# A prologue rearranged: row normalisation on ScalarE, rests on GpSimd, all input loaded first, norms one turn later

## The chip, the cores and the metric

The kernel runs on one core of a Trainium2 chip. The metric is device time in microseconds (us) of one execution. Five engines work side by side: TensorE (PE), VectorE (DVE), ScalarE (ACT), GpSimd (POOL) and SyncE (SP), which issues nearly all DMAs. Each engine works through its own instructions in program order; only semaphores make one wait for another.

## What is computed

One pre-norm transformer layer in f32, B=4 batches of S=1024 tokens with D=128 features: sparse attention (each token keeps its 64 best keys by an index score), then an MLP.

```python
x = x + attn(layernorm(x)); x = x + ffn(layernorm(x))
# attn: qkv projections with rope on q and k, 16 heads of 8
dots = einsum('bthd,bsd->bths', iq, ik)             # 4 index heads of 64
index_scores = sum(relu(dots) * iw[..., None], axis=2)
masked = where(causal, -1e9, index_scores)
_, top_idx = top_k(masked, 64)                      # others get bias -1e30
logits = einsum('bhtd,bhsd->bhts', Q, K) / sqrt(8) + bias
out = softmax(logits) @ V @ wo.T
```

## The kernel before

The program has three blocks one behind the other, with a barrier between them: `project_and_select_first` (the prologue), `attend_all` and `finish_all`. Only the prologue is touched by the change.

The prologue handles the 8 half-batches ("groups" n = 0 to 7, 512 tokens each) in turns m = 0 to 8. In turn m the engines project group m and finish group m-1:

- SP loads x (`xs`, two buffers), stores the index operands of groups 2 to 7 (`store_index`, L439, from the single buffer `kept`) and the three bf16 parts of q and k (`store`, L432) to DRAM. `load_head_group` (L322) brings q and k back, in the layout that attention needs, for head groups 0 and 1 of batch 0: 24 DMAs, issued in turn m == FIRST = 2 (L469). `load` and `store` wait for their data in SP's queue, so all that is behind waits too.
- DVE: `moments` (L488) and `normalise` (L499) make xn; `rope` (L516) multiplies q and k by cos and sin; `rest_of` (L509) and `take_peaks` (L525).
- POOL: `rstd_of` (L660, a power of four numbers a row), `rotate` (L671), `low` (L667), `combine` (L260) of index scores.
- ACT: `turned`, `keep_index` (L595), `values`, `high`, `middle`, `square`, `keep_positive` (L235).
- PE: `index_phase` (L726), `last_key`, `turn` (a transpose), `head_phase` (L755) of group m-1, `norms` (L767).

`keep_index` fills `kept`, which has one buffer, so it waits until the store of the group before has landed:

```python
if n >= 3:
    act.wait_ge(s_st[1], 16 * (n - 2))
```

Between these steps stands the selection for batch 0, cut into 24 chunks of scores and 32 rounds of top-k. A chunk is two dot products on PE (`dots`, L216), relu and weights on ACT, sums on POOL. PE's next chunk waits for the relu of the last (one PSUM buffer, L228). A round (`select`, L299) finds and strikes the 8 best of two row tiles on DVE; it takes 8 rounds a pair, and pairs 0 to 3 are 128+256, 384+512, 640+768 and 896+1024 wide. `plan_first` (L126) gives every chunk and every round a slot; a turn has four slots (`fill(m, 0)` to `fill(m, 3)`), from turn FIRST on. Engines can't leave this order: on DVE, rounds behind a `rope` wait for its projections.

Of the kernel before, what the change touches and what calls it, by code (L numbers as in the profile page):

```python
# [122 lines left out]
FIRST = 2  # L123


def plan_first():  # L126
    slots = SLOTS * (GROUPS * B + 1 - FIRST)
    start = windows(0.05, 0.90)
    chunks_at = [[] for _ in range(slots)]
    for c, aim in enumerate(chunk_times(start, 0.0)):  # L130
        chunks_at[max(1, min(slots - 1, int(aim * slots + 1)))].append(c)
    rounds_at = [[] for _ in range(slots)]
    for p in range(PAIRS):
        for r in range(ROUNDS):
            when = start[p] + (start[p + 1] - start[p]) * r / ROUNDS
            rounds_at[min(slots - 1, int(when * slots + 1))].append((p, r))
    return chunks_at, rounds_at
# [201 lines left out]
def project_and_select_first(nc, t, ident, identb, sel, v_all, iw_all, q_op, k_op, bound, s_init, s_qk):  # L339
# [3 lines left out]
    with ExitStack() as ctx:  # L343
# [20 lines left out]
        xs = sb("xs", [P, 2, NT, D], F32)  # L364
        stats = sb("stats", [P, NT, 6], F32)
        mv = sb("mv", [P, NT, 2], F32)
        var = sb("var", [P, NT], F32)
        rstd = sb("rstd", [P, NT], F32)
# [13 lines left out]
        s_x = [sem(f"x_loaded{h}") for h in range(2)]  # L382
        s_pow = sem("power_filled")
        s_var = sem("variances_ready")
# [43 lines left out]
        def _(sp):  # L428
            def load(n):
                sp.dma_start(xs[:, n % 2], t["x"][n // 2, n % 2]).then_inc(s_x[n % 2], 16)  # L430
# [48 lines left out]
        def _(dve):  # L479
# [8 lines left out]
            def moments(n):  # L488
                x = xs[:, n % 2]
                dve.wait_ge(s_x[n % 2], 16 * (n // 2) + 16)  # L490
                for j in range(NT):
                    chain.mark(nc.vector.bn_stats(stats[:, j], x[:, j]))
                chain.wait()
                for j in range(NT):
                    chain.mark(nc.vector.bn_aggr(mv[:, j], stats[:, j]))
                chain.wait()
                nc.vector.tensor_scalar(var[:], mv[:, :, 1], EPS, None, ALU.add).then_inc(s_var, 1)

            def normalise(n):  # L499

                dve.wait_ge(s_rstd, n + 1)
                if n:
                    dve.wait_ge(s_t, n)
                for j in range(NT):
                    last = nc.vector.tensor_scalar(xn[:, j], xs[:, n % 2, j], mv[:, j, 0:1], rstd[:, j:j + 1],
                                                   ALU.subtract, ALU.mult)
                last.then_inc(s_xn, 1)

            def rest_of(n, a):  # L509

                if n:
                    dve.wait_ge(s_lo, 2 * n)
                dve.wait_ge(s_hi, 2 * n + a + 1)
                nc.vector.tensor_tensor(rest[:, a], rot[:, a], parts[:, a, 0], ALU.subtract).then_inc(s_rest, 1)
# [16 lines left out]

            chain.link(nc.vector.memset(peak[:], 0.0))
            moments(0)
            normalise(0)
            for m in range(NA + 1):
                if m + 1 < NA:
                    moments(m + 1)
                if m == 0:

                    nc.vector.memset(q_op[:], 0.0).then_inc(s_init, 1)  # L540
                fill(m, 0)
                if m + 1 < NA:
# [12 lines left out]
                fill(m, 3)  # L555

            dve.wait_ge(s_peak, NA)
            nc.vector.tensor_reduce(peak2[:], peak[:].rearrange("p (a j h) -> p a h j", a=2, j=NT), AX.X,
                                    ALU.max).then_inc(s_pk, 1)
            dve.wait_ge(s_pt, 1)  # L560
# [3 lines left out]

            chain.link(nc.vector.memset(bound["row"][:], 0.0))
            chain.link(nc.vector.memset(bound["value"][:, 1:2], 0.5))
# [5 lines left out]

            dve.wait_ge(s_root, 1)
            chain.link(nc.vector.tensor_scalar(bound["value"][:, 3:4], bound["value"][:, 2:3], -1.01, None, ALU.mult))
            chain.link(nc.vector.tensor_scalar(bound["row"][:], bound["row"][:], bound["value"][:, 3:4], None, ALU.add))

        @block.scalar
        def _(act):
            def fill(m, q):
                if slot(m, q) is not None:  # L580
                    if slot(m, q) == 0:

                        act.wait_ge(s_v, 2 * FIRST)
                    for c in FIRST_CHUNKS[slot(m, q)]:
                        sel.keep_positive(act, 0, c)

# [40 lines left out]

            turned(0)
            for m in range(NA + 1):
                if m < NA:  # L630
# [21 lines left out]
        def _(pool):  # L652
            chain = Chain(pool, s_chp)

# [5 lines left out]
            def rstd_of(n):  # L660
                pool.wait_ge(s_var, n + 1)

                if n:
                    pool.wait_ge(s_xn, n)
                nc.gpsimd.tensor_tensor(rstd[:], var[:], power[:], ALU.pow).then_inc(s_rstd, 1)
# [16 lines left out]
            rstd_of(0)  # L682
            for m in range(NA + 1):
                if m + 1 < NA:
                    rstd_of(m + 1)
                if m == 0:


                    pool.wait_ge(s_rstd, 2)
                    nc.gpsimd.memset(k_op[:], 1.0).then_inc(s_init, 1)  # L690
                    pool.wait_ge(s_init, 2)
                fill(m, 0)
                fill(m, 1)
                if m:
                    rotate(m - 1, 0)
                    rotate(m - 1, 1)
                fill(m, 2)
# [9 lines left out]
        def _(pe):  # L707
# [72 lines left out]
            for m in range(NA + 1):  # L780
# [7 lines left out]
                fill(m, 1)  # L788
                if m:
                    head_phase(m - 1)  # L790
                fill(m, 2)
                if m:
                    if m == 1:
                        pe.wait_ge(s_tab, 64)
                    norms(m - 1)
                fill(m, 3)

# [822 lines left out]
```

## Time and profile before

| | us |
|---|---|
| median of 3 runs | 842.5 (838.86 to 847.21) |
| the profiled execution, its time | 840.95 |
| its span in the profile | 839.3 |
| prologue in it | 0 to 228.6 |
| PE busy over the span | 651.1 (78%) |
| DVE, ACT busy | 494.4, 494.9 (59%) |
| POOL busy | 308.7 (37%) |

The slices of the profile are a fortieth of the span, 21 us each. The first eleven are the prologue:

```profile
PE   4877507766177899887889897889988888969997
DVE  6438419999717598874758983859976000014442
```

PE is busy 5 tenths or less in the fifth and sixth, and DVE 9 tenths from the seventh to the tenth.

### The profile page before, as it was taken

How to read it: one execution, taken by the hardware profiler on the slowest of the kernel's cores; microseconds unless marked ns; L12 is line 12 of the kernel's file. 1: busy time of each engine (PE TensorE's matmuls, PEld its weight loads, DVE VectorE, ACT ScalarE, POOL GpSimd, SP SyncE). 2: the span in 40 equal slices, each digit the busy share in tenths (PEclk: the TensorE clock that was granted, in tenths of full speed). 3: DMA queues.
4: the chain of work that ended last, by engine and by line, in shares of the span. 5: the costliest groups of instructions: out<-in, count | busy, mean ns of one | idle time of the engine just before them, and what ended most of it. 6: DMA issues, size and time to landing. Idle time of an engine off the chain costs nothing. (4 is left out here: it accounts for less than half of the span.)

```text
span 839.3 us, 16330 instructions
## 1 busy us (share of the span) xinstructions
PE 651.1 (78%) x6116; PEld 265.2 (32%) x6116; DVE 494.4 (59%) x1187; ACT 494.9 (59%) x748; POOL 308.7 (37%) x393
## 2 busy tenths in 40 slices
PE   4877507766177899887889897889988888969997
PEld 2433202323022232232223233223223222335774
DVE  6438419999717598874758983859976000014442
ACT  2356406742155688666668776568867766834442
POOL 4236404642348774017858005868200000000000
PEclk9768557886678899987989999899989898978999
DMA  4112231224200111331021142010212311012211
GB/s 130 51 38 73 88 128 39 88 75 151 75 3 1 32 47 59 102 111 59 2 67 39 64 125 91 22 53 32 66 70 92 116 68 69 6 53 64 76 50 39
DMA packets 31711, 54.80 MB, mean 65 GB/s; under 512 B 2544, under 2 KB 21904, under 8 KB 28560
## 3 DMA queue, kind: packets, MB, share of 16 engines
q1 hardware_dynamic: 31056, 51.66, 19.0%
q0 software_dynamic: 576, 2.10, 0.7%
q8 instruction: 49, 0.80, 0.4%
q14 instruction: 30, 0.25, 0.1%
HBM read 38.51 MB, written 15.20 MB: 64 GB/s over the span
## 5 line engine op out<-in xcount | busy, mean ns | idle before, releaser
L1123 ACT ACTIVATE probs<-ps_s 128x1024 f32<-128x1024 f32 (+3 forms) x352 | 268.1, 817 | 69.3 <-PE ps_s L1008 68.5
L311 DVE MAX8 best<-index 128x8 f32<-128x256 f32 (+7 forms) x256 | 180.5, 746 | 38.5 <-DVEq L174 38.5
L314 DVE MATCH_REPLACE8 index<-best,index 128x256 f32<-128x256 f32 (+7 forms) x256 | 188.0, 742 | 0.0
L1024 PE MATMUL ps_o<-probs,v_op 128*32 128x512 f32 (+3 forms) x1536 | 172.9, 525 | 4.8 <-ACT out_t L1130 4.4
L998 PE MATMUL ps_s<-hidden_t,identb 64*64 64x512 bf16 (+3 forms) x1408 | 127.3, 360 | 44.4 <-ACT probs L1123 22.1
L231 PE MATMUL dots_ps<-idx 64*128 64x512 f32 (+3 forms) x384 | 102.0, 612 | 61.9 <-ACT relu L242 61.9
L1008 PE MATMUL ps_s<-q_op,k_op 51*64 51x512 bf16 (+3 forms) x1408 | 123.2, 347 | 0.0
L242 ACT ACTIVATE relu<-dots_ps 128x1024 f32<-128x1024 f32 (+3 forms) x96 | 78.3, 815 | 63.6 <-PE dots_ps L231 34.4
L290 POOL TENSOR_TENSOR index<-index,relu 128x512 f32<-128x512 f32 (+3 forms) x108 | 108.1, 1001 | 17.7 <-POOL relu L287 11.8
L1238 DVE RECIPROCAL recip<-ps_t 128x16 f32<-128x16 f32 x32 | 8.2, 256 | 149.0 <-PE ps_t L1039 149.0
L998 PEld LDWEIGHTS ps_s<-hidden_t,identb 64*64 64x64 bf16 x1408 | 41.8, 108 | 167.4 <-ACT probs L1123 90.5
L723 PE MATMUL psx<-xT,w 128*128 128x512 f32 x112 | 73.4, 799 | 1.4 <-ACT xT L593 1.4
L231 PEld LDWEIGHTS dots_ps<-idx 64*128 64x128 f32 x384 | 32.7, 208 | 112.3 <-ACT relu L242 97.5
L287 POOL TENSOR_SCALAR relu<-relu,iw_cur 128x512 f32<-128x512 f32 (+3 forms) x108 | 63.4, 587 | 3.9 <-POOLq L174 3.8
L1024 PEld LDWEIGHTS ps_o<-probs,v_op 128*32 128x32 f32 x1536 | 31.1, 110 | 68.9 <-issue 44.6
L1181 POOL COPY v_op<-v_all 128x512 f32 (+1 forms) x8 | 4.7, 610 | 127.6 <-PE ps_o L1024 127.5
L1008 PEld LDWEIGHTS ps_s<-q_op,k_op 51*64 51x64 bf16 x1408 | 43.4, 112 | 8.2 <-issue 1.9
L1186 POOL DMA_DIRECT2D attn_rows<-rows_out x4 | 2.5, 634 | 111.4 <-DVE rows_out L1241 111.4
L608 ACT CAST parts<-rot 128x512 bf16<-128x512 f32 x16 | 9.9, 618 | 47.7 <-POOL rot L678 47.3
L723 PEld LDWEIGHTS psx<-xT,w 128*128 128x128 f32 x112 | 25.8, 251 | 36.8 <-issue 34.8
L285 POOL TENSOR_SCALAR index<-relu,iw_cur 128x512 f32<-128x512 f32 (+3 forms) x36 | 21.1, 586 | 40.0 <-POOLq L174 39.8
L678 POOL TENSOR_TENSOR rot<-by_cos,by_sin 128x512 f32<-128x512 f32 x16 | 20.0, 1267 | 42.3 <-DVE by_sin L523 42.3
(93 smaller groups left out, 709.3 us busy)
## 6 DMA issues: line engine op xcount, KB each, us to landing
q_op<-q_parts SPq DMA_DIRECT2D x32, 192.0 KB
k_op<-k_parts SPq DMA_DIRECT2D x32, 192.0 KB
index_rows<-kept SPq DMA_DIRECT2D x6, 768.0 KB, 3.8
q_op<-q_parts SPq DMA_DIRECT2D x32, 128.0 KB
k_op<-k_parts SPq DMA_DIRECT2D x32, 128.0 KB
q_parts<-parts SPq DMA_DIRECT2D x8, 384.0 KB, 2.7
k_parts<-parts SPq DMA_DIRECT2D x8, 384.0 KB, 2.8
idx<-index_rows SPq DMA_DIRECT2D x6, 512.0 KB, 7.0
```

Of the source, the lines that this page charges most:

```text
L231: last = self.nc.tensor.matmul(self.dots_ps[:, e, 0:wd], self.idx[rows, d, P * i:P * (i + 1)], self.idx[rows, 2, c0:c0 + wd], start=True, ...
L242: self.nc.scalar.activation(self.relu[:, at:at + 2, 0:wd], self.dots_ps[:, :, 0:wd], ACT.Relu).then_inc(self.s_relu, 1)
L285: last = nc.gpsimd.tensor_scalar(dst, r, weight, 0.0, ALU.mult, ALU.add)
L287: chain.link(nc.gpsimd.tensor_scalar(r, r, weight, 0.0, ALU.mult, ALU.add))
L290: last = nc.gpsimd.tensor_tensor(dst, dst, r, ALU.add)
L311: chain.mark(nc.vector.max(self.best[:, e], scores))
L314: chain.mark(nc.vector.match_replace(scores, self.best[:, e], scores, TAKEN))
L723: nc.tensor.matmul(ps[:, bank], w[:, COL[name]:COL[name] + P], xT[:, n % 3], start=True, stop=True).then_inc(s_mm[phase], 1)
L998: nc.tensor.matmul(pair[out, e, 0:wd], identb[rows, rows], hidden_t[rows, j, t0:t0 + wd], start=True, stop=False)
L1008: last = nc.tensor.matmul(pair[out, e, 0:wd], k_op[part, r, 2 * p + e, P * j + rows.start:P * j + rows.stop], q_op[part, r, 2 * p + e, t0: ...
L1024: last = nc.tensor.matmul(ps_o[VW * hl:VW * (hl + 1), t0 - BANK * g:BANK], v_op[:, j, HL * hg + hl, :], probs[:, k % PB, hl, 0:wd], start= ...
L1123: nc.scalar.activation(probs[:, k % PB, 2 * p:2 * p + 2, 0:wd], pair_banks[(2 * k + p) % banks][:, :, 0:wd], ACT.Exp, scale=LOGIT_SCALE).t ...
```

## The change

- Loads: `xs` gets 8 buffers and all eight loads of x are issued at the start, without a wait.
- The 24 DMAs of `load_head_group` move from turn 2 to turn 5 (HEADS_FROM), behind the stores of group 4.
- `normalise` moves from DVE to ACT, as scale and shift; POOL makes both factors with four instructions in place of one; `moments` runs two groups ahead and `var` is POOL's.
- `rest_of` moves from DVE to POOL.
- The fill of `k_op` with ones moves from POOL to DVE (in turn 1); that of `q_op` to DVE's start.
- `norms` and `take_peaks` come one turn later.
- FIRST is 1 rather than 2, and rounds spread up to 1.25 of the turns: the last four of pair 3 run behind the last turn, between the small steps of the bound.

```diff
-FIRST = 2
+FIRST = 1
+HEADS_FROM = 5
+FIRST_END = 1.25
...
-    start = windows(0.05, 0.90)
+    start = windows(0.05, FIRST_END)
...
+            for n in range(2, NA):
+                load(n)
             for m in range(NA + 1):
-                if m + 2 < NA:
-
-                    sp.wait_ge(s_xn, m + 1)
-                    load(m + 2)
...
-                if m == FIRST:
-
-                    sp.wait_ge(s_st[0], 16 * 2 * FIRST)
+                if m == HEADS_FROM:
+
+                    sp.wait_ge(s_st[0], 16 * 2 * GROUPS)
...
             chain.link(nc.vector.memset(peak[:], 0.0))
+            nc.vector.memset(q_op[:], 0.0).then_inc(s_init, 1)
             moments(0)
-            normalise(0)
+            moments(1)
             for m in range(NA + 1):
-                if m + 1 < NA:
-                    moments(m + 1)
-                if m == 0:
-
-                    nc.vector.memset(q_op[:], 0.0).then_inc(s_init, 1)
+                if m + 2 < NA:
+                    moments(m + 2)
                 fill(m, 0)
-                if m + 1 < NA:
-                    normalise(m + 1)
                 fill(m, 1)
+                if m >= 2:
+                    take_peaks(m - 2)
                 if m:
                     if m == 1:
+                        nc.vector.memset(k_op[:], 1.0).then_inc(s_init, 1)
                         dve.wait_ge(s_tab, 64)
                     rope(m - 1, 0)
                     rope(m - 1, 1)
                 fill(m, 2)
-                if m:
-                    rest_of(m - 1, 0)
-                    rest_of(m - 1, 1)
-                    take_peaks(m - 1)
                 fill(m, 3)
...
+            def normalise(n):
+
+                act.wait_ge(s_rstd, n + 1)
+                if n:
+                    act.wait_ge(s_t, n)
+                for j in range(NT):
+                    last = nc.scalar.activation(xn[:, j], xs[:, n, j], ACT.Identity, bias=shift[:, n % 2, j:j + 1],
+                                                scale=rstd[:, n % 2, j:j + 1])
+                last.then_inc(s_xn, 1)
...
+                roots.link(nc.gpsimd.tensor_scalar(shift[:, e], mv[:, e, :, 0], -1.0, None, ALU.mult))
+                roots.link(nc.gpsimd.tensor_scalar(var[:, e], mv[:, e, :, 1], EPS, None, ALU.add))
+                roots.link(nc.gpsimd.tensor_tensor(rstd[:, e], var[:, e], power[:], ALU.pow))
+                nc.gpsimd.tensor_tensor(shift[:, e], shift[:, e], rstd[:, e], ALU.mult).then_inc(s_rstd, 1)
+
+            def rest_of(n, a):
```

SP's queue around the last of the 24 DMAs, before: behind them stand the load of x for group 5 and the index store of group 3.

```order
L333 DMA q_op<-q_parts 8x4096
L335 DMA k_op<-k_parts 8x4096
L430 DMA xs<-in_x 128x4x128 [waits xn_ready]
L444 DMA index_rows<-kept 384x1x512 [waits index_operands_made]
L437 DMA q_parts<-parts 128x3x512 [waits low_parts_of_heads,middle_parts_of_heads]
```

The same place in the changed kernel: the 24 DMAs stand behind the stores of group 4, and right behind them the index store of group 6, then the q and k stores of group 5 and the index store of group 7.

```order
L339 DMA q_op<-q_parts 8x4096
L341 DMA k_op<-k_parts 8x4096
L452 DMA index_rows<-kept 384x1x512 [waits index_operands_made]
L445 DMA q_parts<-parts 128x3x512 [waits low_parts_of_heads,middle_parts_of_heads]
L445 DMA k_parts<-parts 128x3x512 [waits low_parts_of_heads,middle_parts_of_heads]
L452 DMA index_rows<-kept 384x1x512 [waits index_operands_made]
```

No load of x is left there, but a store of `kept` is: another group's.

DVE in turn 7 of the changed kernel: the peaks of group 5, the rope of group 6, then the first round of pair 3 (896 and 1024 wide). In the kernel before, pair 3 begins in turn 6, before the rope of group 5.

```order
L522 TENSOR_TENSOR peak<-psx,peak 128x128 [waits peaks_taken,norms_ready]
L514 TENSOR_TENSOR by_cos<-psx,cos 128x512 [waits rotated,heads_projected]
L515 TENSOR_TENSOR by_sin<-psx,sin 128x512
L514 TENSOR_TENSOR by_cos<-psx,cos 128x512 [waits rotated,heads_projected]
L515 TENSOR_TENSOR by_sin<-psx,sin 128x512
L317 MAX best<-index 128x8 [waits index_ready,selection_chain_a]
L317 MAX best<-index 128x8 [waits selection_chain_a]
L320 MATCH_REPLACE index<-best,index 128x896 [waits selection_chain_a]
L320 MATCH_REPLACE index<-best,index 128x1024 [waits selection_chain_a]
```

So all eight rounds of pair 3 now stand behind the rope of group 6.

## Rows read from the trace of the kernel before

**Rows 1.** Busy time by stage: stretch, its length, each engine's, granted clock, DMA share, GB/s
```profile
0.00:34.40 34.40, 19.73 (x88) 9.89 (x89) 19.18 (x47) 10.86 (x23) 12.78 (x11) 0.93 0.25 79
34.40:65.10 30.70, 24.54 (x86) 11.39 (x82) 12.08 (x46) 16.04 (x34) 12.13 (x16) 0.61 0.18 61
65.10:93.90 28.80, 19.74 (x80) 8.29 (x78) 23.48 (x77) 20.21 (x36) 19.47 (x21) 0.80 0.26 82
93.90:124.00 30.10, 7.11 (x34) 3.55 (x32) 1.34 (x10) 2.36 (x3) 3.60 (x3) 0.56 0.33 120
...
143.90:166.70 22.80, 17.17 (x72) 7.17 (x70) 21.83 (x48) 17.16 (x31) 15.06 (x15) 0.87 0.25 82
166.70:184.90 18.20, 11.19 (x53) 5.48 (x51) 18.06 (x38) 8.00 (x16) 9.30 (x9) 0.88 0.24 86
184.90:206.20 21.30, 14.63 (x52) 7.16 (x49) 21.30 (x33) 6.05 (x13) 4.76 (x4) 0.66 0.45 149
206.20:228.60 22.40, 7.01 (x24) 2.63 (x21) 19.28 (x36) 4.55 (x8) 7.58 (x7) 0.65 0.20 66
...
235.00:839.30 604.30, 516.27 (x5606) 203.99 (x5606) 337.25 (x814) 396.10 (x561) 211.61 (x297) 0.92 0.18 58
```

**Rows 2.** Waits from 60 to 130: who waited for whom, us, times, longest
```profile
DVE stats L492 <- DMA xs<-in_x: 30.1, 1, 30.1
ACT kept L601 <- DMA index_rows<-kept: 28.0, 1, 28.0
```

**Rows 3.** Timeline: start, us, engine, line, operation; first head load, load and store behind
```profile
71.37 0.93 SPq L333 DMA_DIRECT2D q_op<-q_parts  x1
...
99.62 0.68 SPq L430 DMA_DIRECT2D xs<-in_x  x1
100.36 9.92 SPq L444 DMA_DIRECT2D index_rows<-kept  x1
...
124.46 1.07 ACT L601 COPY kept<-psx 128x512 f32<-128x512 f32 x2 [28.04 <-DMA index_rows<-kept]
```

**Rows 4.** Stretches, as in rows 1, around the next 12 head loads, issued from 282.27
```profile
286.00:290.00 4.00, 1.98 (x24) 0.45 (x24) 0.00 (x0) 3.94 (x6) 3.51 (x7) 0.89 0.28 66
...
302.00:306.00 4.00, 4.00 (x50) 1.35 (x52) 4.00 (x8) 3.77 (x6) 3.67 (x6) 1.00 0.15 59
...
310.00:314.00 4.00, 4.00 (x52) 1.36 (x52) 4.00 (x9) 3.24 (x4) 2.98 (x5) 1.00 0.00 0
```

**Rows 5.** Groups on DVE up to 228.6: count, busy us, mean ns, idle before
```profile
L505 DVE TENSOR_SCALAR xn<-xs,mv,rstd 128x128 f32<-128x128 f32 x32 | 13.5, 604 | 3.6 <-POOL rstd L665 3.5
L514 DVE TENSOR_TENSOR rest<-rot,parts 128x512 f32<-128x512 f32 x16 | 11.5, 751 | 1.8 <-ACT parts L608 1.7
L522 DVE TENSOR_TENSOR by_cos<-psx,cos 128x512 f32<-128x512 f32 x16 | 10.9, 683 | 23.7 <-PE psx L723 23.7
...
L540 DVE MEMSET q_op<- 128x4096 uint32 x1 | 3.5, 3472 | 0.8 <-issue 0.8
```

**Rows 6.** The same on POOL
```profile
L678 POOL TENSOR_TENSOR rot<-by_cos,by_sin 128x512 f32<-128x512 f32 x16 | 20.0, 1267 | 42.3 <-DVE by_sin L523 42.3
...
L665 POOL TENSOR_TENSOR rstd<-var,power 128x4 f32<-128x4 f32 x8 | 8.2, 1026 | 35.1 <-DVE var L497 35.0
L690 POOL MEMSET k_op<- 128x8192 bf16 x1 | 6.9, 6924 | 0.1
```

**Rows 7.** Timeline in turn 2: chunks on PE and the relu behind the heads
```profile
44.93 0.80 PE L231 MATMUL dots_ps<-idx 64*128 64x128 f32 x4
...
50.56 5.20 PE L723 MATMUL psx<-xT,w 128*128 128x512 f32 x8
...
60.51 1.65 PE L231 MATMUL dots_ps<-idx 64*128 64x384 f32 x4 [3.90 <-ACT relu L242]
```

**Rows 8.** Timeline: starts of two rounds of pair 3, one behind the other
```profile
187.50 2.21 DVE L311 MAX8 best<-index 128x8 f32<-128x896 f32 x2
...
191.88 2.21 DVE L311 MAX8 best<-index 128x8 f32<-128x896 f32 x2
```

More of the change, by code:

```diff
@@ L1 @@
+import itertools
 from contextlib import ExitStack
@@ L131, in plan_first @@
         chunks_at[max(1, min(slots - 1, int(aim * slots + 1)))].append(c)
-    rounds_at = [[] for _ in range(slots)]
+    rounds_at = [[] for _ in range(slots + 1)]
     for p in range(PAIRS):
@@ L381, in project_and_select_first @@
         s_tab = sem("tables_loaded")
-        s_x = [sem(f"x_loaded{h}") for h in range(2)]
+        s_x = [sem(f"x_loaded{n}") for n in range(NA)]
         s_pow = sem("power_filled")
+        s_root_ch = sem("inverse_root_chain")
         s_var = sem("variances_ready")
@@ L488, in moments @@
             def moments(n):
[L489 to L490 removed]
+                x = xs[:, n]
+                dve.wait_ge(s_x[n], 16)
+                dve.wait_ge(s_var, n)
                 for j in range(NT):
@@ L493, in moments @@
                 chain.wait()
+                if n >= 2:
+                    dve.wait_ge(s_rstd, n - 1)
                 for j in range(NT):
[L495 to L514, printed above, removed]
+                    last = nc.vector.bn_aggr(mv[:, n % 2, j], stats[:, j])
+                last.then_inc(s_var, 1)
             def rope(n, a):
@@ L550, in _, with next_round @@
                 fill(m, 2)
-                if m:
-                    rest_of(m - 1, 0)
-                    rest_of(m - 1, 1)
-                    take_peaks(m - 1)
                 fill(m, 3)
+            left = iter(FIRST_ROUNDS[-1])
+            def next_round():
+                for p, r in itertools.islice(left, 1):
+                    sel.select(dve, picks, 0, p, r)
+            chain.mark(nc.vector.memset(bound["row"][:], 0.0))
+            chain.link(nc.vector.memset(bound["value"][:, 1:2], 0.5))
+            next_round()
+            take_peaks(NA - 1)
             dve.wait_ge(s_peak, NA)
@@ L563, in _ @@
             nc.vector.tensor_tensor(peak_product[:], peak_t[:, 0:1], peak_t[:, 1:2], ALU.mult).then_inc(s_pk, 1)
-            chain.link(nc.vector.memset(bound["row"][:], 0.0))
-            chain.link(nc.vector.memset(bound["value"][:, 1:2], 0.5))
+            next_round()
             dve.wait_ge(s_hb, 1)
@@ L575, in _ @@
             chain.link(nc.vector.tensor_scalar(bound["row"][:], bound["row"][:], bound["value"][:, 3:4], None, ALU.add))
+            for p, r in left:
+                sel.select(dve, picks, 0, p, r)
         @block.scalar
@@ L660, in rstd_of @@
             def rstd_of(n):
+                roots.restart()
                 pool.wait_ge(s_var, n + 1)
+                if n >= 2:
+                    pool.wait_ge(s_xn, n - 1)
+                e = n % 2
+                roots.link(nc.gpsimd.tensor_scalar(shift[:, e], mv[:, e, :, 0], -1.0, None, ALU.mult))
[3 more added lines that the diff above has]
+            def rest_of(n, a):
                 if n:
-                    pool.wait_ge(s_xn, n)
-                nc.gpsimd.tensor_tensor(rstd[:], var[:], power[:], ALU.pow).then_inc(s_rstd, 1)
+                    pool.wait_ge(s_lo, 2 * n)
+                pool.wait_ge(s_hi, 2 * n + a + 1)
+                nc.gpsimd.tensor_tensor(rest[:, a], rot[:, a], parts[:, a, 0], ALU.subtract).then_inc(s_rest, 1)
             def low(n, a):
@@ L682, in _ @@
             rstd_of(0)
+            rstd_of(1)
             for m in range(NA + 1):
[L684 to L691, printed above, removed]
+                if m + 2 < NA:
+                    rstd_of(m + 2)
                 fill(m, 0)
@@ L696, in _ @@
                     rotate(m - 1, 1)
+                    rest_of(m - 1, 0)
+                    rest_of(m - 1, 1)
                 fill(m, 2)
@@ L788, in _ @@
                 fill(m, 1)
+                if m >= 2:
+                    if m == 2:
+                        pe.wait_ge(s_tab, 64)
+                    norms(m - 2)
                 if m:
@@ L791, in _ @@
                 fill(m, 2)
[L792 to L795, printed above, removed]
                 fill(m, 3)
+            norms(NA - 1)
             pe.wait_ge(s_pk, 1)
```

23 lines of the change are left out of this document (15 added, 8 removed).

## The prediction, made before the changed kernel ran

> **What bounds the kernel now.** I read the busy time by stage first. The prologue ends at 228.6; behind it lie 604.3 us of attention and MLP and some 6 us of passage between the blocks, in which the change touches nothing [rows 1]. The reader should see three kinds of stage. Turns 2 and 3 (34.4 to 93.9, two turns of 30.7 and 28.8 us) have no full engine in the first of them: PE 24.5 of 30.7 at a granted clock of 0.61, DVE 12.1, ACT 16.0. Here the engines wait for each other. From 93.9 to 124.0 nothing runs: DVE 1.3 us, ACT 2.4, PE 7.1, all before the stop or at its end. From 143.9 on DVE is full (21.8 of 22.8, 18.1 of 18.2, 21.3 of 21.3): it is the bound, with rope, norm work and above all selection rounds.
>
> The list of waits says what the hole is: DVE waited 30.1 us for a load of x, and ACT 28.0 us for the store of `kept` [rows 2]. These are two waits for the same thing. The timeline shows it [rows 3]: SP issues the first of the 24 head loads at 71.37, is through with them only at 99.6, then issues the load of x and at 100.36 the index store; ACT goes on at 124.46. So 53.1 us pass from the first head load to the landing of a store that stands behind them. The price is not one of this moment: the next 12 head loads are issued from 282.27, and DMA is still at work from 302 to 306 and at rest from 310 [rows 4], so 12 take up to 28 us and 24 between 50 and 55. The DMA share there is 0.28 falling to 0.15 of 16 engines: few of them carry the loads.
>
> **The Trainium skill on this price.** "DMA: Bandwidth & Descriptors", section "Why a DMA increments its semaphore by 16 and not by 1", says that a DMA issued this way uses only as many engines as divide the outermost dimension of both sides, and the lowest-numbered ones. The outermost dimension of the source here is 3, 2 or 8, which would put 64+64+8 KB of each three loads on engine 0, 1.11 MB for all 24; at the page's 27 GiB/s per engine (its "Specifications") that is an estimate of 38 us, so by it all would land 13 us earlier than by the rows, and the end would be 841 in place of 854. By the rows it is 854, and the measured 53.1 decides; with few engines at work the trace agrees.
>
> **The change part by part.**
>
> DVE loses 13.5 us of normalising and 11.5 of rests [rows 5]. It gains the fill of k_op: between 3.5 (the fill of q_op, half as many bytes a word [rows 5]) and 6.9 us (the same fill on POOL [rows 6]). It lies in turn 1 before the first rope, where DVE waits for PE: most of the 23.7 us idle before by_cos [rows 5] are there. I take nothing; without that cover it would cost its 3.5 to 6.9. So DVE has some 20 us less work, but that counts only where DVE is the bound.
>
> ACT gains 32 rows of normalising, between 0.2 and 0.4 us each (an estimate from its copies of 8 and 256 columns), 1.2 us a turn. ACT had 16.0 of 30.7 and 20.2 of 28.8 busy in the two turns with most chunks [rows 1]: room, but it stands in a chain (below). POOL pays 1.27 us for each of 16 rests, as for a rotation of the same shape [rows 6], and for three more small instructions a group between 0.1 and 1.0 us each (the power itself takes 1.0 [rows 6]); I take 0.3. On the path this counts once, in front of the first transpose, with the fill of q_op now ahead of the first moments: about 2 us later. Before, the second transpose waited 1.4 us behind the fills, which it no longer does. Turn 1 so begins at about 20, as before.
>
> Start of turn 2. Turn 1 now holds chunks 0 to 5. The first four take 5.6 us between 44.93 and 50.56 [rows 7]; the two others have the relu behind the squares: 3.9 us of wait on PE [rows 7] and about 3 us of products. The 4 us that PE waited for squares in old turn 1 go, as norms come later. 34.4 + 5.6 + 6.9 - 4.0 = 43.
>
> Turns 2 to 5. They hold 4, 5, 2 and 4 chunks. The anchors are old turns: 22.8 us with five chunks and 18.2 with none, both at clock 0.87 with DVE full, and 30.7 and 28.8 with seven chunks at 0.61 and 0.80 [rows 1]. DVE is not the bound in the new ones: a turn has two to five rounds of 1.2 to 3.3 us, rope 2.7 and moments 1.3, together 13 to 15. What bounds them is a chain that the change leaves: heads on PE, rope, rotation, high part, squares, the relu of the chunk behind, and only then PE's next chunk (the 3.9 us above). PE's own part, with nothing to wait for, is 10 to 11 us (11.2 busy in the turn without chunks [rows 1]); the chain adds 5 to 6, each chunk about 2 through ACT. That gives 23.5 for four chunks, 24 for five of which two are small, 13 for turn 4 with its two chunks, of which none waits behind the squares. Turn 2 gets 1 more for a clock near 0.6. Sum 24.5 + 24 + 13 + 23.5 = 85, so turn 6 begins at 128. The store of group 4 needs its middle and low parts; it is in SP's queue last of turn 5, and these come some 4 us into turn 6. The head loads go out from **132**. The ends: four turns at PE's bare 11 us and 2 per chunk are 74, the loads then from 121; with 3 us more each, at the slow clock, they are 98, the loads from 145.
>
> Where the stall goes. The load of x is out of the way. The store of `kept` is not: behind the 24 loads stands the store of group 6, and `keep_index(7)` waits for it. That is old turn 4 again with other numbers. Turn 6 (three chunks, 21 us) ends at about 148. The store lands at 132 + 53.1 + 1 = **186** (1 more for the q and k stores of group 4 ahead, whose landing the old loads had waited for). ACT stands for 38 us. Queued behind: values and `last_key` on PE, behind that norms and heads of group 6, behind these on DVE the rope of group 6, and all eight rounds of pair 3.
>
> From there to the end, all serial:
> - last key, norms and q products, at the slow clock after such a hole: 7.3
> - rope of group 6: 5.3
> - three rounds of pair 3 at 4.38 (187.50 to 191.88 [rows 8]): 13.1
> - peaks of group 6, then heads and rope of group 7: k products may only start behind the peaks: 5.3
> - five more rounds: 21.9
> - masks, reductions, bound: 3.2
>
> Together 56. The prologue ends at 186 + 56 = **242**, 13.4 us later than 228.6. On the profiled execution's 840.95: **854**. That one lies 1.5 us under the median of 842.5, so the step against the median is 12, or 1.4%.
>
> In one sentence: the same 53 us are paid later, where less work is left to fill them, and the DVE time that is saved lies where DVE waits.
>
> **The rivals.**
>
> *Turns or loads are quicker.* If turns 2 to 5 take 74, the head loads start at 121, the store lands at 175 and the end is 231: 843, no change. For it: no xn and no norms in the way, and no DVE bound. Against: old turns 2 and 3 were not short for lack of DVE. It decides where the loads start at 118.6: then the end is 228.6. The same end comes if the loads land sooner, after 40 us in place of 53 (twelve are bounded only from above, at 28 [rows 4]): 132 + 1 + 40 + 56 = 229, 841; against it stands the one measured landing. This is what the rule of "DMA: Bandwidth & Descriptors" above would make of the time.
>
> *The hole closes (other side).* The store of group 6 might not be held, if the loads ran beside it, or were landed by the time turn 7 asks. Then turn 7 starts at 148, its 56 us end at 204, which is 25 less: 816. From a landing at 174 on it is no gain. For it: the two waits are on separate transfers, and the change removes one. Against: both ended within 2 us of each other with the store behind all 24 [rows 3], and 12 loads took over 20 us again later [rows 4].
>
> *The slow clock everywhere.* PE had 0.61 and 0.80 in old turns 2 and 3; with 3 us more a turn the loads start at 145 and the end is at 255: 867.
>
> *POOL becomes the bound.* It would have 20 us more in rests: about 15 us in a turn with four chunks, under 23. It would lengthen such turns by no more than 2 to 3, or 8 in all: 862.
>
> **How the numbers follow.** Forecast (stall moved, end later): 0.62, own range 846 to 862. Quicker turns 0.10, quicker loads 0.06: 838 to 846. Hole closes: 0.12, 810 to 830. Slow clock or POOL: 0.10, 862 to 870. The range from 838 to 864 leaves out the closed hole and most of the last. About 1%, 8.4 us, is what a measurement can tell from no change; slower by more means over 851. Of the forecast's 0.62 some 0.44 lies above that, with the last case 0.54; faster by over 1% 0.13; the rest 0.33.
>
> **What would show it.** A wait of 30 to 40 us of ACT for the store of `kept` at 145 to 186, with DVE idle before the rope of group 6; first head load issued at 125 to 140; 53 us from it to the end of that wait; eight rounds of pair 3 behind it; no wait for x past the start; fill of k_op in idle time. I am wrong if that wait is under 15 us, if turns 2 to 5 take under 75 us together, or if the part behind the prologue differs from 610.7 by more than 2.

## The result and the profile after

The changed kernel takes **846.1 us** (median of 20 runs, 841.0 to 851.6), the kernel before beside it 841.8 (835.7 to 847.7): ratio **1.0054**, interval 1.0030 to 1.0078, some 4.5 us. The forecast was 854, 12 us over the median. Each ratio here and below compares executions of the chip's faster state alone, while the medians are over all, so the two can differ by up to 0.4%. The span of the profiled execution is 842.7 us, 3.4 more than before: 2.1 in the prologue, which ends at 230.7 and not at 228.6, and 1.3 behind it.

Busy time by stage, the view of [rows 1], with the stretches set at the new turns:

```profile
0.00:42.80 42.80, 25.17 (x104) 12.37 (x104) 22.06 (x61) 21.52 (x49) 16.01 (x33) 0.92 0.31 88
42.80:64.40 21.60, 15.95 (x68) 6.88 (x66) 14.77 (x53) 16.46 (x32) 16.03 (x18) 0.82 0.21 74
64.40:86.20 21.80, 16.66 (x73) 7.39 (x71) 17.76 (x55) 17.36 (x36) 17.11 (x20) 0.81 0.21 73
86.20:99.70 13.50, 13.50 (x60) 6.49 (x58) 5.11 (x13) 7.51 (x19) 8.89 (x12) 0.83 0.33 117
99.70:120.00 20.30, 14.22 (x64) 6.77 (x62) 17.06 (x38) 16.20 (x32) 16.22 (x18) 0.92 0.22 79
120.00:141.10 21.10, 16.55 (x66) 7.04 (x66) 15.64 (x29) 16.79 (x32) 14.53 (x14) 0.86 0.25 79
141.10:178.70 37.60, 6.59 (x30) 3.37 (x28) 3.63 (x5) 2.61 (x5) 6.31 (x6) 0.55 0.27 101
178.70:190.30 11.60, 6.82 (x27) 2.94 (x27) 5.91 (x9) 5.02 (x12) 4.14 (x4) 0.79 0.62 200
190.30:230.00 39.70, 8.02 (x25) 2.79 (x22) 37.20 (x60) 4.22 (x8) 10.37 (x10) 0.59 0.13 43
236.30:842.70 606.40, 516.86 (x5606) 204.06 (x5606) 337.64 (x814) 396.56 (x561) 212.22 (x297) 0.91 0.18 58
```

Turns 2 to 5 are the four stretches from 42.8 to 120.0. The hole that was at 93.9 is now at 141.1 to 178.7, and longer. Behind it DVE is full (37.2 of 39.7): the late rounds.

The waits up to 250 us (waiter, who it waited for, us in total, times, longest), in the form of [rows 2], name the same store for ACT, while the wait of 30.1 us for x is gone. The line on `peak` has grown from 2.5 us in all to 55.0: 36.9 of them are DVE standing for group 5's norms, queued on PE behind group 7's products:

```profile
DVE peak L522 <- PE psx L793: 55.0, 6, 36.9
ACT kept L609 <- DMA index_rows<-kept: 35.0, 1, 35.0
PE psx L744 <- ACT kept L609: 34.5, 2, 31.6
```

The timeline of SP and ACT, as in [rows 3]: first head load, last head load, index store, and ACT going on 51.9 us after the first load:

```profile
126.80 0.94 SPq L339 DMA_DIRECT2D q_op<-q_parts  x1
...
151.93 3.46 SPq L341 DMA_DIRECT2D k_op<-k_parts  x1
155.43 0.61 SPq L452 DMA_DIRECT2D index_rows<-kept  x1
...
178.70 1.07 ACT L609 COPY kept<-psx 128x512 f32<-128x512 f32 x2 [34.96 <-DMA index_rows<-kept]
```

The timeline of DVE behind the hole (the first 0.3 us on `peak`, then rope(6), the first of three rounds, peaks and the first rope of group 7, its second, and the last operation of the prologue):

```profile
181.65 0.29 DVE L522 TENSOR_TENSOR peak<-psx,peak 128x128 f32<-128x128 f32 x1 [36.92 <-PE psx L793]
184.25 0.69 DVE L514 TENSOR_TENSOR by_cos<-psx,cos 128x512 f32<-128x512 f32 x1 [2.31 <-PE psx L744]
...
187.17 2.21 DVE L317 MAX8 best<-index 128x8 f32<-128x896 f32 x2
...
200.29 0.28 DVE L522 TENSOR_TENSOR peak<-psx,peak 128x128 f32<-128x128 f32 x1
200.49 0.68 DVE L514 TENSOR_TENSOR by_cos<-psx,cos 128x512 f32<-128x512 f32 x1
...
204.08 0.69 DVE L514 TENSOR_TENSOR by_cos<-psx,cos 128x512 f32<-128x512 f32 x1 [2.31 <-PE psx L744]
...
230.36 0.34 DVE L571 TENSOR_SCALAR bound_row<-bound_row,bound 1x512 bf16<-1x512 bf16 x1
```

### The profile page after: what moved, and what is told of

It is laid out like the page before. It is cut to its first block and busy times, and to the rows that moved or that the text cites. A ratio compares the mean times of both kernels' runs of the same rounds, so it can differ in the third digit from the quotient of the medians.

```text
span 842.7 us, 16365 instructions
## 1 busy us (share of the span) xinstructions
PE 641.7 (76%) x6116; PEld 261.0 (31%) x6116; DVE 478.1 (57%) x1132; ACT 504.8 (60%) x780; POOL 326.1 (39%) x432
## 5 line engine op out<-in xcount | busy, mean ns | idle before, releaser
L237 PE MATMUL dots_ps<-idx 64*128 64x512 f32 (+3 forms) x384 | 98.4, 592 | 44.5 <-ACT relu L248 44.5
L744 PE MATMUL psx<-xT,w 128*128 128x512 f32 x112 | 72.0, 781 | 42.8 <-ACT kept L609 34.5
```

The source lines that it names most:

```text
L237: last = self.nc.tensor.matmul(self.dots_ps[:, e, 0:wd], self.idx[rows, d, P * i:P * (i + 1)], self.idx[rows, 2, c0:c0 + wd], start=True, ...
L744: nc.tensor.matmul(ps[:, bank], w[:, COL[name]:COL[name] + P], xT[:, n % 3], start=True, stop=True).then_inc(s_mm[phase], 1)
```

## Experiments: where the hole stands, and what it costs

Ratios are to the kernel before, run beside each. **Head loads back in turn 2**, in the changed kernel:

```diff
-HEADS_FROM = 5
+HEADS_FROM = 2
```

> The changed kernel with one number undone: the 24 head loads stand in turn 2 again (HEADS_FROM = 2), all else as changed. Theory (the hole is a fixed price of a store of kept that lands behind 24 loads, and the static order lets no engine use it, wherever it lies): first load at 69, the store of group 3 lands 52 us later at 121, ACT waits 35 us for it at the start of turn 4 in place of turn 7, the prologue ends at 231 as now, ratio to the kernel before 1.00 to 1.01. Rival (my sentence that a late hole costs more than an early one, as less work is left to fill it): an early hole is partly filled by DVE's later rounds, the prologue ends 8 to 12 us earlier, ratio 0.985 to 0.99.

Measured: 842.4 us, ratio 1.0041 (1.0002 to 1.0080); ACT waits 33.0 us for the store. That is the changed kernel's own ratio (1.0054) within the intervals. The first load went out at 75.8 (69 forecast), and the prologue ended at 235.5 in the profiled execution, no earlier than with the loads in turn 5. So "paid later, where less work is left to fill them" was no cause of a loss: the block is not cheaper in turn 2 than in turn 5.

**Input at once, in the kernel before**: `xs` with eight buffers and eight semaphores, all loads ahead of the loop.

```diff
-                if m + 2 < NA:
-                    sp.wait_ge(s_xn, m + 1)
-                    load(m + 2)
+            for n in range(2, NA):
+                load(n)
```

> The kernel before with one part of the change alone: eight buffers for x and all eight loads issued at the start. Theory (x and the store of kept waited for the same 24 loads): DVE's 30 us wait for x goes, but ACT still waits about 26 us for the store of group 3, so the time falls by 0 to 3 us, ratio 0.996 to 1.0. Rival (the load of x was what held the turn): the hole closes, 20 us and more are saved, ratio under 0.98.

Measured: 842.5 us, ratio 1.0049 (1.0001 to 1.0097), a little above the range of my theory. DVE's wait for x is gone, ACT still waits 26.5 us for the store. The prologue ended at 223.3 in the profiled execution, 5.3 us earlier than in the kernel before, but 615.5 us lay behind it and not 610.7, though nothing there was touched. In the ten kernels here that leave that part alone it took 608.8 to 615.5 us, so that a step of a few us in the prologue can be lost in it. In the time, of two waits behind one cause, taking one away gave nothing.

**The same loads in four pieces** of 6 DMAs, in the changed kernel and in the one before. (The block is 24 DMAs; the expectations count 12 to the piece and 48 to the block, which is twice too many. The edit is as they say.)

```diff
-                if m == HEADS_FROM:
-
-                    sp.wait_ge(s_st[0], 16 * 2 * GROUPS)
-                    sp.wait_ge(s_init, 2)
-                    load_head_group(sp, t, q_op, k_op, s_qk, 0, 0)
-                    load_head_group(sp, t, q_op, k_op, s_qk, 0, 1)
+                if 3 <= m < 7:
+                    if m == 3:
+                        sp.wait_ge(s_st[0], 16 * 2 * GROUPS)
+                        sp.wait_ge(s_init, 2)
+                    load_head_group(sp, t, q_op, k_op, s_qk, 0, (m - 3) // 2, ((m - 3) % 2,))
```

(The last argument picks one half of the partitions.)

> The changed kernel with the first two head groups loaded in four pieces of 12 DMAs, one after the stores of each of turns 3, 4, 5 and 6, where the changed kernel issues 48 in one block in turn 5. Same bytes, same destinations, nothing left out. Theory (the block as a whole holds ScalarE, since the store of kept lies behind 52 us of loads in one queue; a piece of about 13 us lands before the next turn needs its store): ScalarE's longest wait for kept falls from 35.0 us to under 5, the prologue ends at 195 to 200 instead of 230.7, and the kernel takes 842.7 - 33 = 810 us (ratio 0.955 to 0.97). Rival A (the loads take their time from whatever lies beside them, so four pieces hold four turns 8 to 10 us each): 840 to 850, ratio 0.99 to 1.01, with waits for kept or for parts in turns 4 to 7. Rival B (without the hole VectorE's rounds of the first selection bound the prologue, so that only half of the hole comes out): 822 to 828, ratio 0.975 to 0.985.

> The kernel before with the same four pieces of 12 DMAs in turns 3, 4, 5 and 6 (it issued 48 in turn 2). Nothing left out. With the run above it tells what the change is worth where the hole is gone in both. Theory (the hole of 28 us in the kernel before is of the same kind, and the hole hid what the change gives per turn): ratio to the kernel before 0.965 to 0.98, that is 812 to 825 us, and 5 to 12 us slower than the changed kernel in pieces, since its turns are longer by the normalising on VectorE. Rival (the change gives nothing per turn even with the hole gone, since it only moves work to ScalarE and GpSimd, which wait as often): the two in pieces within 3 us of each other. Second rival (VectorE is the bound of the prologue of before as soon as the hole closes, so that closing gives less than half of it): 830 or more.

Measured: changed in pieces 811.8 us, ratio 0.9615 (0.9580 to 0.9650); before in pieces 817.4, 0.9691 (0.9645 to 0.9738). The hole is gone in the changed one; ACT's waits for the store between 100 and 200 are down to:

```profile
ACT kept L608 <- DMA index_rows<-kept: 1.4, 2, 0.9
```

and its prologue ends at 198.2, 32.5 us earlier, nearly all of the 35. With the hole closed the change is worth 0.7 to 0.8% in the medians; the intervals of the two just touch, and the two prologues end at 198.2 and 197.8 in the profiled executions, so this gain is not shown. ACT begins turn 7 at 145.33 in the changed kernel and at 157.50 in the one before:

```profile
145.33 1.07 ACT L608 COPY kept<-psx 128x512 f32<-128x512 f32 x2 [0.87 <-DMA index_rows<-kept]
```

```profile
157.50 1.07 ACT L600 COPY kept<-psx 128x512 f32<-128x512 f32 x2 [0.23 <-DMA index_rows<-kept]
```

Yet both prologues end at 198. From 143 to 191 DVE is busy 47.3 of 48 us in the kernel before and 39.1 in the changed one, which has its rounds left over for the end:

```profile
143.00:191.00 48.00, 22.04 (x76) 9.64 (x74) 47.31 (x73) 11.05 (x23) 11.29 (x11) 0.72 0.43 130
```

```profile
143.00:191.00 48.00, 18.99 (x74) 7.73 (x72) 39.13 (x60) 10.86 (x22) 19.15 (x17) 0.61 0.40 117
```

**The late rounds.** First `FIRST_END = 0.90` in the changed kernel, then 1.0 in the changed kernel in pieces:

> The changed kernel with FIRST_END back at 0.90, the value of the kernel before (the list of chunks moves with it), all else as changed. Nothing left out. Of the 8 pair rounds of 4.4 us that the changed kernel runs behind the hole (three after rope(6), five after rope(7)), two are left there; six move ahead of it, into turns in which VectorE is busy 79 of 121 us. Theory (the tail of 52 us behind the hole is long because of the late rounds, 35 us of it; the change keeps them for after the hole, in which VectorE stands idle for 34 of 38 us): the tail falls to 25 to 32 us, turns 2 to 6 grow by 5 to 12 us in all, 825 to 835 us, ratio 0.98 to 0.99. Rival (the tail is bound by the turn that follows the hole, projections and copies of group 7 and its norms, and the rounds only fill it): the tail stays over 44 us, 838 to 850, ratio 0.995 to 1.01.

> The kernel of the run that loads the head groups in four pieces in the changed kernel, with FIRST_END at 1.0 where the change has 1.25. Nothing left out. In the piece-loading kernels the changed one was 12 us ahead of the one before when turn 7 began (145.3 against 157.5) and ended its prologue at the same time (198), as VectorE had five pair rounds (22 us) left behind rope(7). Theory (those late rounds give the lead back; VectorE had idle time of some 10 us in turns 6 to 8 and more ahead): prologue ends at 187 to 193, 801 to 807 us, ratio 0.95 to 0.956. Rival (VectorE is full from turn 2 on, so that rounds moved ahead lengthen those turns by as much): 809 to 815, ratio 0.958 to 0.965.

Measured: with the hole 840.8 us, ratio 0.9994 (0.9956 to 1.0031). The tail did fall, from 52.0 to 32.1 us, but the hole's end moved from 178.7 to 194.9: six rounds, 26 us of work, went from the tail to ahead of it. The plan moves the chunks too, and 24 of them in place of 21 now stand in the turns up to 5; chunks and rounds together made the turns 16 us longer, and how much is due to each was not taken apart.

```profile
194.90 0.59 ACT L609 COPY kept<-psx 128x512 f32<-128x512 f32 x1 [32.77 <-DMA index_rows<-kept]
...
226.68 0.34 DVE L571 TENSOR_SCALAR bound_row<-bound_row,bound 1x512 bf16<-1x512 bf16 x1
```

My theory was right on the tail and wrong on the turns (5 to 12 forecast), and so on the time (825 to 835). Still, the changed kernel's loss against the kernel before (ratio 1.0054) is gone with the late rounds, by intervals that just touch: they are the likely source of the 4.5 us. Without the hole 1.0 gave 805.0 us, ratio 0.9536 (0.9479 to 0.9593), the prologue ending at 192.7, as expected; one wait of 6.7 us for the store of `kept` is left there.

**The two moves between engines undone**: rows normalised and rests taken on VectorE again, in the changed kernel and in the one in pieces with 1.0.

```diff
 # VectorE, in turn m
                 fill(m, 0)
+                if m + 1 < NA:
+                    normalise(m + 1)
                 fill(m, 1)
...
                 fill(m, 2)
+                if m:
+                    rest_of(m - 1, 0)
+                    rest_of(m - 1, 1)
```

> The changed kernel with the two moves between engines undone: rows normalised on VectorE (four tensor_scalar a turn, after the first piece of selection) and the rests on VectorE (two a turn, after the third piece), where the change has them on ScalarE and GpSimd. All else as changed: x at once, norms a turn later, late rounds, head loads in turn 5. Nothing left out. VectorE gets back 8 x (1.1 + 1.3) = 19 us, of which some 14 us before the hole. Theory (these moves are what shortens turns 2 to 6, and the hole of 35 us keeps its length, only starting later): ScalarE stands at kept 8 to 14 us later than at 178.7, with 33 to 36 us of wait as before, tail 52 to 56 us: 850 to 858 us, ratio 1.01 to 1.02 to the kernel before. Rival (the step of the prediction that the saved time of VectorE lies where VectorE waits): no term moves by over 2 us, 843 to 849, ratio 1.000 to 1.006.

> The same two moves undone in the kernel without the hole (head groups in four pieces, FIRST_END at 1.0), which ran at 805.0 us and ended its prologue at 192.7. Nothing left out. Theory (without the hole VectorE is close to full from turn 5 on, and 19 us more of its work is paid nearly in full): the prologue ends at 203 to 211, 815 to 823 us, ratio 0.966 to 0.975. Rival (the work falls into waits of VectorE for projections, by_cos 26.8 us and peak 17.6 us in that run): up to 4 us more, 805 to 809, ratio 0.953 to 0.959.

Measured: 851.8 us, ratio 1.0111 (1.0072 to 1.0150), against 1.0054 with the moves, so they seem to give some 5 us; the intervals just overlap, and the traces, with prologues of 236.5 and 230.7, agree. In pieces 809.0, 0.9621 (0.9542 to 0.9699), against 0.9536, intervals that overlap, and the prologue ends at 194.1, 1.4 us later. There my theory (203 to 211) fell and the rival held: nearly all of the 19 us of work fell into waits of VectorE. With the hole, the trace says where the 5 us lie. ACT goes on at 179.69, only 1.0 later: ahead of the hole 14 us more of DVE's work cost 1 us, against my theory of 8 to 14. Behind it the tail is 56.8 us and not 52.0: four rests, and 1.9 us of wait for a high part.

```profile
179.69 1.07 ACT L621 COPY kept<-psx 128x512 f32<-128x512 f32 x2 [34.35 <-DMA index_rows<-kept]
...
192.53 1.29 DVE L522 TENSOR_TENSOR rest<-rot,parts 128x512 f32<-128x512 f32 x2
...
207.84 0.68 DVE L522 TENSOR_TENSOR rest<-rot,parts 128x512 f32<-128x512 f32 x1
210.46 0.69 DVE L522 TENSOR_TENSOR rest<-rot,parts 128x512 f32<-128x512 f32 x1 [1.93 <-ACT parts L628]
```

## Experiments: why the loads take 52 us

**More DMA engines**: one DMA per block of 8 partitions, 48 of 64 KB, in the changed kernel and in the one before.

```diff
-            q_dst = q_op[at:at + DK * n, r].rearrange("p h t -> p (h t)")
-            sp.dma_start(q_dst, q[0:n]).then_inc(s_qk[r], 16)
-            k_dst = k_op[at:at + DK * n, r].rearrange("p h t -> p (h t)")
-            sp.dma_start(k_dst, k[part:part + 1].broadcast_to([n, DK, HL * S])).then_inc(s_qk[r], 16)
-            at += DK * n
+            for i in range(n):
+                q_dst = q_op[at:at + DK, r].rearrange("p h t -> p (h t)")
+                sp.dma_start(q_dst, q[i]).then_inc(s_qk[r], 16)
+                k_dst = k_op[at:at + DK, r].rearrange("p h t -> p (h t)")
+                sp.dma_start(k_dst, k[part]).then_inc(s_qk[r], 16)
+                at += DK
```

> The changed kernel with the head loads cut otherwise: one DMA for every 8 partitions (48 of 64 KB for the two head groups, in place of 24 of 192, 128 and 64 KB), the same bytes to the same places. Theory (the 52 us are those of the one or two DMA engines that carry nearly all of a load, because its source has an outermost dimension of 3 or 2): the store behind the loads lands 20 to 25 us after the first, ACT's wait falls from 35 us to under 8, the prologue ends 27 us earlier, ratio about 0.97, if the other loads of this kind in attention cost nothing. Rival (the bytes or the number of packets set the 52 us, not how they spread): the wait stays at 35 us or grows with the issues, ratio 1.0 to 1.01.

> The same cut of the head loads in the kernel before. Theory: the 28 and 30 us waits for the store of kept and for x fall under 5 us, the prologue ends 25 us earlier at about 203, ratio about 0.97; DVE is then full from turn 3 on. Set beside the changed kernel with the same cut this gives what the rest of the change is worth without a hole: by my sums the changed one (150 plus 52) ends at 202, so the two are within 3 us. Rival: no gain, as above.

Measured: 841.3 us, ratio 0.9984 (0.9918 to 1.0051), and 838.2, 0.9957 (0.9901 to 1.0012). ACT still waits 30.3 and 26.5 us. My theory fell: the time from the first load to the landing of `kept` (below: the drain) is 47.2 us in place of 51.9, and 51.5 in place of 53.1 in the kernel before. The stretch of the drain, changed and then spread:

```profile
126.80:178.70 51.90, 16.99 (x74) 7.75 (x70) 12.47 (x20) 12.66 (x24) 14.86 (x13) 0.65 0.28 101
```

```profile
126.70:173.90 47.20, 16.97 (x72) 7.72 (x70) 12.45 (x20) 12.64 (x23) 14.83 (x13) 0.66 0.58 109
```

The DMA share doubles, 0.28 to 0.58, and the rate is 101 and 109 GB/s: twice the engine time for the same bytes. More engines carry the loads, and it looks as if they wait for something common. The prologues do end earlier, at 226.8 and 222.3, but more time passes behind them: 622.2 and 618.4 us, where it was 612.0 and 610.7. Spread in this order, the attention's own head loads cost more.

**The order of destinations.** The spread run writes q and then k to the same 8 partitions. Three orders of the same 48 DMAs do not (loops per head group; j is the block of 8 partitions):

```
halves in turn:   q: for j: low half, high half;  then k: the same
two sources:      for j: q low, k high;           then for j: q high, k low
one half:         low half: q for all j, k for all j;  then the high half
```

> The changed kernel with the head loads one DMA per 8 partitions, as in the run that spread them, but in another order: partition block j of the low half, then block j of the high half (64 partitions on), all of q first and then all of k, where the spread run wrote q and k to the same 8 partitions one after the other. Same bytes, nothing left out. The spread run moved 60 to 94 GB/s whatever its number of DMA engines, ScalarE waiting 30.3 us. Theory (the rate is set by the few partitions that the loads in flight write, by which the Trainium skill's page SBUF, section on the DMA port swizzle, gives partitions 64 apart ports of their own): the drain goes at 100 GB/s or more, from about 47 us down to 30 to 35, ScalarE's wait for kept falls from 30.3 to 13 to 20, span 825 to 835. Rival (the rate is set at the source, or per core, so that the order of destinations does not matter): rate 60 to 80 GB/s and a wait of 27 to 33 us as before.

> As the run with the halves in turn (33.6 us from the first head load to the landing of kept), but each q load to one half of the partitions is followed by a k load to the other half: the halves still alternate, while no two loads in succession read the same source row, which they did in that run. Same bytes, nothing left out. Theory (destinations set the rate): 31 to 37 us, ScalarE's wait for kept 14 to 20, span 806 to 816. Rival (what helped was that the same source rows were read twice in succession): 44 to 49 us and a wait of 27 to 33, span 835 or more.

> As the run that spread the loads over 8-partition DMAs (47.2 us), but in each half all six q loads and then all six k loads, so that loads in succession write different blocks of the same half of the partitions, where the spread run wrote q and k to one block one after the other. Same bytes, nothing left out. Theory (it takes both halves at once; within one half the loads in flight share too little): 43 to 49 us, wait 26 to 33, span 835 to 845. Rival (it is enough that loads in succession write different blocks of 8 partitions, each with ports of its own by the Trainium skill's page SBUF, section on the port swizzle): 31 to 37 us, wait 14 to 20, span 806 to 816.

Measured (one run each): 812.2, 804.4 and 811.3 us; the drain takes 33.7, 32.0 and 32.4 us; ACT waits 16.7, 15.0 and 14.4. In the first two the drain came as forecast, while the spans, 810.5 and 802.7 us, lie under my ranges (825 to 835 and 806 to 816), as the part behind the prologue fell too. The drain of the last one:

```profile
126.80:159.20 32.40, 16.51 (x82) 8.06 (x81) 12.43 (x20) 12.85 (x24) 14.78 (x13) 0.81 0.60 156
```

Reading one source row twice in succession was not it (second order), nor the two halves (third, where my theory fell and the rival held to the number): it is enough that loads in succession do not write the same 8 partitions. The Trainium skill's page "SBUF — State Buffer", section "Door 1: The DMA port swizzle (why `[64,N]` ≈ `[32,N]`)", ties a DMA's rate to the number of ports that its partitions reach, and puts such a block of 8 partitions on two of 16. In the three orders each load writes to other ports by that table than the one before it, in the spread run every second one to the same; the runs agree, if loads that follow each other are in flight together, which no trace here shows. (Two blocks 32 partitions apart share their ports by the table, but never follow each other in these orders.) Whether the 24 large DMAs in a better order would do as well was not tried.

The loads of the attention gain too. Behind the first attention product there are 606.2 us in the changed kernel and 590.6 with the halves in turn:

```profile
236.50:842.70 606.20, 516.86 (x5606) 204.03 (x5606) 337.64 (x814) 396.56 (x561) 212.22 (x297) 0.91 0.18 58
```

```profile
219.90:810.50 590.60, 512.70 (x5606) 204.36 (x5606) 337.03 (x814) 396.24 (x561) 211.55 (x297) 0.93 0.32 60
```

PE, DVE, ACT and POOL have the same instructions in both. Of the 15.6 us, PE's idle time is 11.4, and 4.2 are its busy time, at a granted clock of 0.93 and not 0.91. The wait that is gone is one for the head loads; in the changed kernel it was

```profile
PE ps_s L1020 <- DMA k_op<-k_parts: 19.3, 7, 5.3
```

**In the kernel before** the halves in turn do the same:

> The kernel before with its head loads as 8-partition DMAs that alternate between the low half of the partitions and the one 64 on, q first and then k (what the changed kernel was given in the run with the halves in turn). Nothing left out. Theory (few partitions at a time limit a head load in any kernel; alternate halves give about 100 GB/s or more, and the attention's own head loads gain too): the kept wait of 28 us falls to 5 to 14, the prologue ends at 208 to 216, and 600 us or less lie behind it where 610.7 did: 805 to 820 us, ratio 0.955 to 0.975. Rival (only the changed kernel gains by it, since the x loads, which lie behind the head loads in the kernel before and not in the changed one, hold VectorE anyway): 830 to 840, ratio 0.985 to 1.0.

Measured: 803.8 us, ratio 0.9537 (0.9472 to 0.9602); ACT waits 10.7 us, and behind the first attention product 590.9 us remain of 604.3. Beside the spread run of the same kernel this is the order alone, for the drain and for the part behind the first attention product; spread first, then the halves in turn:

```profile
66.00:117.50 51.50, 20.43 (x80) 8.41 (x78) 19.10 (x58) 18.24 (x30) 17.86 (x18) 0.69 0.59 95
229.00:840.70 611.70, 515.69 (x5606) 204.86 (x5606) 338.65 (x814) 396.15 (x561) 212.51 (x297) 0.92 0.37 57
```

```profile
67.10:103.00 35.90, 20.75 (x82) 8.45 (x78) 19.09 (x59) 18.20 (x30) 17.91 (x18) 0.73 0.61 138
213.70:804.60 590.90, 511.28 (x5606) 203.97 (x5606) 338.26 (x814) 396.02 (x561) 212.07 (x297) 0.93 0.32 59
```

**Pieces, order and FIRST_END at 1.0 together**, in the changed kernel:

> The changed kernel with three edits together: the first head groups in four pieces (q of a group in one turn, k in the next, turns 3 to 6), every head load as 8-partition DMAs that alternate between the two halves of the partitions, and FIRST_END at 1.0. Nothing left out. Theory (the gains are of different stages and add: 33 us of hole, some 6 us of late rounds, and about 10 us behind the prologue by faster head loads in the attention, 596.4 against 606.4 us in the profiled executions): 788 to 800 us, ratio 0.93 to 0.948. Rival (the 10 us behind the prologue were chance or clock in one execution): 801 to 808.

Measured: **783.3 us**, ratio **0.9299** (0.9249 to 0.9349), under the range of my theory. This beats both kernels.

## Why the prediction was wrong in size, and what of it held

Direction and mechanism held: the hole moved and did not close, ACT stood 35.0 us (38 forecast) for the store of `kept` behind the head loads, DVE idle before the rope of group 6, eight rounds of pair 3 behind; k_op's fill took 6.9 us of idle time, the upper of the two bounds (both fills write 16 KB a partition, so "half as many bytes a word" was no ground for the lower); the part behind the prologue moved by 1.3 us (2 allowed, less than its own scatter of 608.8 to 615.5). The size, 854, was wrong by 8 us against the median: of a step of 12 us some 4.5 came. The prologue ends at 230.7, 11.3 before the forecast 242; 1.3 more behind it, and 1.8 by which the median lies over the profiled execution, hid part of that. The 11.3 split over three terms of the sum:

- **"Sum 24.5 + 24 + 13 + 23.5 = 85, so turn 6 begins at 128"** is the step that failed most. The turns took 21.6 + 21.8 + 13.5 + 20.3 = 77.2 us. The three with four or five chunks were each 2 to 3 us too long in my sum, turn 4 half a us too short. PE stood 5.6 us for the relu in turn 2 and 5.1 in turn 3, as I had put the chain (5 to 6); in turn 5 it did not stand for it at all. What was too large was "each chunk about 2": PE was busy 16.0 and 16.7 us in turns 2 and 3, which over the 11.2 of the turn without chunks leaves 1.1 to 1.2 a chunk. The clock was higher too: 0.82 in turn 2, for which I had added 1 us for one near 0.6, and 0.81 to 0.92 in all three. How much is the clock's was not taken apart. DVE's rounds were misread as well (turn 2 holds seven and not up to five; DVE busy 5.1 to 17.8 us a turn and not 13 to 15), but DVE was not the bound. The stores of group 4 came 6.8 us into turn 6, not 4. So the first load went out at 126.8, not 132: 5.2.
- **"132 + 53.1 + 1 = 186"**: the landing came 51.9 us after the first load: 2.1.
- **"Together 56"**: 52.0. Key, norms and q products took 5.6 (7.3), rope of group 6 2.9 (5.3), three rounds 13.1 (13.1), peaks and rope of group 7 5.0 (5.3), as its q products were ready, five rounds with the reductions among them 23.8 (21.9), the end 1.7 (3.2): 4.0.

The sentence **"the same 53 us are paid later, where less work is left to fill them, and the DVE time that is saved lies where DVE waits"** was right in that the block was paid later at nearly its old price (51.9), wrong in "where less work is left" (with the loads in turn 2 the kernel takes the same time) and half right in the last part: ahead of the hole putting the work back cost 1.0 us, behind it 4.8. The **rule on DMA engines**, by which the loads would land after 38 us and the end be 841 (53.1 less 38 is 15 us and not 13, so 839 by my own sum), was not borne out as the price: with the loads spread the drain was still 47.2. That 841 lies near the result is no support for it, as the measured landing was 51.9.

So the expected gain went here: 25 us of work off DVE and a wait of 30 us for x removed are worth about nothing while one store stands behind 52 us of loads, and the rounds kept for behind the hole took back what the moves between engines gave (5 us each, by intervals that just touch). What each of the other parts (x at once, norms a turn later) adds to the shorter turns was not taken apart.

## What to carry to other kernels

Ask first what is queued behind a block of transfers, and split the block so that each piece lands before the next store or load in that queue is needed: 30 us here, where moving the block gave nothing. When several waits end within a few us of each other, look for their one cause; removing one of them leaves the time. Order small transfers so that successive ones write different partitions, and judge a DMA rate by the share together with the bytes: a share that doubles at the same rate means that the engines wait.

## What was not expected of the hardware

Successive loads to the same 8 partitions cost nearly half as much again: 47.2 us for 48 loads in that order, 32.0 to 33.7 in three others (one run each), and 51.5 against 35.9 in the kernel before; same bytes, same size and number of DMAs. It held behind the prologue as well: in the kernel before, 611.7 us behind the first attention product in that order and 590.9 with the halves in turn. PE's 19.3 us of waits for k_op in the attention had pointed there. Twice as many DMAs without the better order made that part longer and not shorter.
